# Two graph-attention layers: the loop of the first layer by tiles instead of pairs, with one turn of lag between engines, and the spilled edges' scores on VectorE

## What was changed

The block of constants and weights loses its barrier: its parts become functions at the head of each engine's stream in the main block, x's first rows are loaded first, and the edge rows' store follows the loads. The loop of the first layer goes by tiles, its stages one turn apart; folds come in two halves. There are five gather buffers (four before), three sets of diagonals (two), two product tiles (one). The products with the three spilled slots are fused on VectorE with the scale and the sum that ScalarE did. In the second layer, TensorE's weighted sum, ScalarE's copy and VectorE's finish of a tile come a turn later.

```diff
-    GR, ER, HR = 4, 6, 8
+    GR, ER, HR, DR = 5, 6, 8, 3
     LEAD = 5
+    AHEAD = 2 * LEAD
...
-            for t in range(T):                       # lists_tensor
-                (transposes, weighted sum of t)
+            for t in range(T + 1):
                 if t + 1 < T:
                     edge_scores(t + 1)
+                if t >= 1:
+                    weighted(t - 1)
+                if t < T:
+                    transposes(t)
...
+            for t in range(T + 1):                   # lists_scalar
+                if t >= 1:
+                    copy_weights(t - 1)
+                if t < T:
+                    own_weights(t)
...
-        early = [1 + 3 * t // 2 for t in range(2 * LEAD)]
+        early = [1, 2, 4, 5, 6, 8, 9, 10, 12, 13]
+        LAST = T + 12
...
+                for t in range(-2, LAST):            # TensorE, first layer
+                    if t + 2 < T:
+                        owners(t + 2)
+                    scan = t + AHEAD + 1
+                    if AHEAD <= scan < T:
+                        folds(scan, 0, PIECES // 2)
...
+                    if 0 <= t - 4 < T:
+                        weighted(t - 4)
+                    if t % 2 and 0 <= t - 9 < T:
+                        second.tensor_tr(pe, (t - 9) // 2)
+                    if t % 2 == 0 and 0 <= t - 10 < T:
+                        second.tensor_pr(pe, (t - 10) // 2)
+                    if AHEAD <= scan < T:
+                        folds(scan, PIECES // 2, PIECES)
+                    pair = (t + AHEAD - 3) // 2
+                    if t % 2 and LEAD <= pair < PAIRS:
+                        offsets(off_ps, pair, 1)
...
-                    act.wait_ge(s_prod, 2 * t + 2)
-                    for s in range(SLOTS):
-                        last = nc.scalar.activation(prod[:, s, :], prod[:, s, :], ACT.Copy, scale=G[q][:, s, RN:RN + 1],
+                    act.wait_ge(s_prod, (1 + C) * t + 1)
+                    for s in range(K):
+                        last = nc.scalar.activation(prod[p][:, s, :], prod[p][:, s, :], ACT.Copy, scale=G[q][:, s, RN:RN + 1],
                                                     accum_out=score[p][:, s:s + 1])
...
+                for t in range(-1, LAST):            # ScalarE, first layer
+                    if t + 1 < T:
+                        copy_owners(t + 1)
+                    if t % 2 and 0 <= t - 11 < T:
+                        second.scalar_rows(act, (t - 11) // 2)
+                    if t % 2 == 0 and 0 <= t - 10 < T:
+                        second.scalar_hT(act, (t - 10) // 2)
+                    if t % 2 and 0 <= t - 7 < T:
+                        second.scalar_root(act, (t - 7) // 2)
+                    if 0 <= t - 2 < T:
+                        weights(t - 2)
+                    if t % 2 == 0 and 0 <= t - 8 < T:
+                        second.scalar_h(act, (t - 8) // 2)
...
-                    nc.vector.tensor_tensor(prod[:, K:SLOTS, :], G[q][:, K:SLOTS, 0:D], Esb[t % ER][:, :, 0:D],
-                                            ALU.mult).then_inc(s_prod, 1)
+                    for c in range(C):
+                        nc.vector.scalar_tensor_tensor(out=prod[p][:, K + c, :], in0=G[q][:, K + c, 0:D],
+                                                       scalar=G[q][:, K + c, RN:RN + 1], in1=Esb[t % ER][:, c, 0:D],
+                                                       op0=ALU.mult, op1=ALU.mult,
+                                                       accum_out=score[p][:, K + c:K + c + 1]).then_inc(s_prod, 1)
...
+                for t in range(-1, LAST):            # VectorE, first layer
+                    if t % 2 == 0 and 0 <= t - 8 < T:
+                        second.vector_stats(dve, link, (t - 8) // 2)
+                    if 0 <= t - 3 < T:
+                        spill_weights(t - 3)
+                    if 0 <= t - 1 < T:
+                        products(t - 1)
+                    pair = (t + AHEAD - 4) // 2
+                    if t % 2 == 0 and LEAD <= pair < PAIRS:
+                        offsets(off_ps, pair, 1)
+                    if 2 <= t + 3 < T:
+                        owner_mask(t + 3)
+                    if AHEAD <= t + AHEAD < T:
+                        extract(t + AHEAD)
+                    if t + 1 < T:
+                        select(t + 1)
+                    if 0 <= t - 5 < T:
+                        finish(t - 5)
...
```

More of the change, by code:

```diff
@@ L142, in adjacency_layers @@
         hT = [take(TB * D).rearrange("p (s c) -> p s c", s=TB) for _ in range(2)]
[L143 to L147, removed]
+        assert pos[0] <= g_at + GR * SLOTS * ROW
+        prod = [sb(f"prod{p}", [P, SLOTS, D]) for p in range(2)]
+        qksq = [prod[p][:, 0:2 * TB, :] for p in range(2)]
+        wraw = prod[0][:, 0:3, :].rearrange("p s c -> p (s c)")
+        diag = [sb(f"diag{p}", [P, K, D]) for p in range(DR)]
         W = [sb(f"W{p}", [P, C, P]) for p in range(2)]
@@ L197, in load_piece @@
             sp.dma_start(ring_i[m % RING], adj_t[t, :, f * PIECE:(f + 1) * PIECE]).then_inc(s_adj[m % RING], 16)
[L199 to L282, removed]
@@ new lines, in loads_sync, with load_x @@
+        def loads_sync(sp):
+            def load_x(b):
+                sp.dma_start(res[:, 8 * b:8 * b + 8, :], x_t[:, 8 * b:8 * b + 8, :]).then_inc(s_x[b], 16)
+            load_x(0)
+            for k, m in enumerate((wq, wk, w)):
+                sp.dma_start(wraw[:, k * D:(k + 1) * D], m).then_inc(s_w, 16)
+            sp.dma_start(avec[:, 0:1], a_vec[D:2 * D].rearrange("(p o) -> p o", o=1)).then_inc(s_w, 16)
+            sp.dma_start(avec[:, 1:2], a_vec[0:D].rearrange("(p o) -> p o", o=1)).then_inc(s_w, 16)
+            sp.dma_start(bcol[:, :], b_w.rearrange("(p o) -> p o", o=1)).then_inc(s_w, 16)
+            sp.dma_start(brow[:, 0:D], b_w.rearrange("(o p) -> o p", o=1)).then_inc(s_w, 16)
+            sp.dma_start(brow[:, D:D + 1], b_a.rearrange("(o p) -> o p", o=1)).then_inc(s_w, 16)
+            for b in range(1, 4):
+                load_x(b)
+            for m in range(RING):
+                load_piece(sp, m)
+            for b in range(4, 8):
+                load_x(b)
+            sp.wait_ge(s_edged, 1)
+            for p, tab in enumerate((tab0, tab1)):
+                sp.dma_start(tab[0:1, :], edge_row[:, p, :]).then_inc(s_edge, 16)
@@ new lines, in constants_gpsimd @@
+        def constants_gpsimd(pool):
+            link = Chain(pool, s_cpool)
+            link(nc.gpsimd.memset(ident[:, :], 0.0))
+            nc.gpsimd.affine_select(out=ident[:, :], in_=ident[:, :], compare_op=ALU.not_equal,
+                                    fill=1.0, base=0, pattern=[[-1, P]], channel_multiplier=1).then_inc(s_const, 1)
+            nc.gpsimd.memset(ones[:, :], 1.0).then_inc(s_const, 1)
+            nc.gpsimd.memset(ones16[:, :], 1.0).then_inc(s_const, 1)
+            nc.gpsimd.iota(word_at[:, :], [[0, 2], [1, HALF]], base=0, channel_multiplier=0,
+                           allow_small_or_imprecise_dtypes=True).then_inc(s_const, 1)
+            link(nc.gpsimd.memset(below[:, :], 0.0))
+            nc.gpsimd.affine_select(out=below[:, :], in_=below[:, :], compare_op=ALU.is_ge,
+                                    fill=1.0, base=0, pattern=[[-1, P]], channel_multiplier=1).then_inc(s_const, 1)
+            nc.gpsimd.iota(iota[:, :], [[1, EDGES]], base=0, channel_multiplier=0,
+                           allow_small_or_imprecise_dtypes=True).then_inc(s_const, 1)
+            nc.gpsimd.iota(edge_at[:, :], [[P, C]], base=K, channel_multiplier=1,
+                           allow_small_or_imprecise_dtypes=True).then_inc(s_const, 1)
+            nc.gpsimd.iota(code0[:, :, :, :], [[0, 2], [HALF, 2], [0, TOP]], base=1 - EXP0 * WORDS,
+                           channel_multiplier=0, allow_small_or_imprecise_dtypes=True).then_inc(s_const, 1)
+            nc.gpsimd.iota(own_code[:, :], [[P, T]], base=1, channel_multiplier=1,
+                           allow_small_or_imprecise_dtypes=True).then_inc(s_const, 1)
+            nc.gpsimd.iota(owner[:, :, ID], [[0, T]], base=0, channel_multiplier=1,
+                           allow_small_or_imprecise_dtypes=True).then_inc(s_const, 1)
@@ new lines, in adjacency_layers, with weights_tensor @@
+        CONSTANTS = 10
+        def weights_tensor(pe):
+            pe.wait_ge(s_const, 2)
+            pe.wait_ge(s_w, 128)
+            nc.tensor.transpose(ps[3][:, 0:D], wraw[:, 0:D], ident[:, :])
+            nc.tensor.transpose(ps[3][:, D:2 * D], wraw[:, D:2 * D], ident[:, :])
+            nc.tensor.matmul(ps[3][:, 2 * D:3 * D], wraw[:, D:2 * D], wraw[:, 0:D], start=True, stop=True).then_inc(s_wt, 1)
+            nc.tensor.transpose(ps[7][:, 0:D], wraw[:, 2 * D:3 * D], ident[:, :])
+            nc.tensor.matmul(ps[7][:, D:D + 2], wraw[:, 2 * D:3 * D], avec[:, :], start=True, stop=True)
+            nc.tensor.matmul(ps[7][:, 2 * D:3 * D], ones[0:1, :], brow[0:1, 0:D], start=True, stop=True)
+            pe.wait_ge(s_asum, 1)
```

(211 more changed lines are left out.)

81 lines of the change are left out of this document (43 added, 38 removed).

## The program it belongs to

```python
h = relu(layernorm(x))
Q, K = cos_normalize(h @ Wq.T), cos_normalize(h @ Wk.T)
att = softmax(where(adj > 0, K @ Q.T, NEG))            # first layer
prop = where(any(adj, axis=1), att @ h, h)
x = x + 0.5 * prop + 0.5 * h
h = relu(layernorm(x))                                  # second layer
g = h @ W.T + b_W
e = leaky(g @ a1 [:, None] + g @ a2 [None, :] + b_a)    # slope 0.2
x = x + softmax(where(adj > 0, e, NEG)) @ g
```

## Where the time went without the edit

| what | value |
|---|---|
| time, median of three | 1773.98 us |
| profiled execution, its span | 1771.93 us, 1770.1 us |
| busy: TensorE, VectorE, ScalarE, GpSimd | 1052.4, 1013.4, 714.7, 1143.1 us |
| HBM read, written | 349.51 MB, 12.72 MB |
| GpSimd gathers, L779 (first layer) and L415 (second) | 576 each, 968 and 951 ns |
| chain that ended last | GpSimd 37%, issue 21%, TensorE 18%, VectorE 11%, ScalarE 9% |
| VectorE's wait at the barrier of the first block | 20.9 us |

### Its profile

One profiled execution on the slowest core, in us unless ns is written; L12 is line 12 of the kernel. 1 busy time (PEld: TensorE's weight loads), 2 busy tenths in 40 slices (PEclk: granted clock), 3 DMA queues, 4 the chain that ended last, 5 costly groups with the idle time before them and its releaser, 6 DMA issues.

```text
span 1770.1 us, 19479 instructions
## 1 busy us (share of the span) xinstructions
PE 1052.4 (59%) x4937; PEld 792.8 (45%) x4937; DVE 1013.4 (57%) x4044; ACT 714.7 (40%) x2594; POOL 1143.1 (65%) x1200
## 2 busy tenths in 40 slices
PE   2976666767677676776644335555555554555455
PEld 1644344444445454454444234444444444444444
DVE  2886477767777768768665334444444444444443
ACT  2542245545555546546567522222222222222222
POOL 0224666665666666666667647777777777777775
PEclk9988688888887888877867666666666666666666
DMA  7999999999999999999622212222222222222221
GB/s 242 382 366 342 388 377 379 370 356 377 370 364 369 361 354 370 369 354 366 220 52 58 52 43 59 59 60 59 59 58 59 61 59 59 60 60 59 59 60 44
DMA packets 109406, 363.63 MB, mean 205 GB/s; under 512 B 24933, under 2 KB 58088, under 8 KB 76520
## 3 DMA queue, kind: packets, MB, share of 16 engines
q1 hardware_dynamic: 55272, 277.05, 39.5%
q0 software_dynamic: 36864, 76.75, 18.8%
q10 hardware_dynamic: 17152, 8.52, 1.8%
HBM read 349.51 MB, written 12.72 MB: 205 GB/s over the span
## 4 chain that ended last, share of the span: by engine, by line
POOL 37%; issue 21%; PE 18%; DVE 11%; ACT 9%; DMA 3%; POOLq 0%; ACTq 0%; DVEq 0%
POOL arena L415 31%; PE ps L849 8%; PE ps L820 6%; ACT prod L933 5%; POOL arena L779 4%; DMA arena<-in_adj_dram 3%; ACT diag L943 2%; DVE prod L1131 2%; PE ps L837 1%; DVE R L1113 1%; DVE R L1112 1%; POOL res L766 1%; POOL arena L765 1%; DVE prod L1133 1%; DVE top L1047 1%
## 5 line engine op out<-in xcount | busy, mean ns | idle before, releaser
L779 POOL DMA_INDIRECT arena<-tab,idx_all x576 | 557.4, 968 | 288.7 <-issue 166.1
L415 POOL DMA_INDIRECT arena<-tab,idx_all x576 | 547.8, 951 | 198.3 <-issue 175.2
L820 PE MATMUL ps<-arena,fold 128*128 128x512 fp8e4 x1024 | 278.7, 427 | 21.0 <-DMA arena<-in_adj_dram 21.0
L849 PE MATMUL ps<-arena,diag 128*128 128x130 f32 x768 | 149.9, 367 | 187.8 <-issue 141.2
L462 ACT ACTIVATE arena<-arena,negm 128x390 f32<-128x390 f32 x64 | 39.7, 621 | 547.4 <-DVE negm L518 547.4
L451 PE MATMUL ps<-arena,diag 128*128 128x130 f32 x768 | 189.9, 437 | 90.4 <-ACT diag L465 90.4
L933 ACT ACTIVATE prod<-prod,arena 128x128 f32<-128x128 f32 x576 | 222.5, 389 | 36.9 <-DVE prod L1133 36.9
L849 PEld LDWEIGHTS ps<-arena,diag 128*128 128x128 f32 x768 | 135.1, 269 | 207.5 <-issue 193.1
L451 PEld LDWEIGHTS ps<-arena,diag 128*128 128x128 f32 x768 | 170.7, 332 | 115.0 <-ACT diag L465 115.0
L442 PE MATMUL ps<-ident,arena 128*128 128x128 f32 x192 | 54.8, 419 | 257.8 <-ACT arena L462 257.8
L488 DVE TENSOR_SCALAR share<-ps,none_all 128x1 f32<-128x1 f32 x64 | 14.0, 219 | 331.9 <-PE ps L451 331.9
(11 more groups left out here) (167 smaller groups left out, 1928.5 us busy)
## 6 DMA issues: line engine op xcount, KB each, us to landing
arena<-in_adj_dram SPq DMA_DIRECT2D x256, 1024.0 KB, 11.7
arena<-tab,idx_all POOLq DMA_INDIRECT x1152, 2.6
tab<-arena ACTq DMA_DIRECT2D x16, 260.0 KB, 14.0
tab<-tw ACTq DMA_DIRECT2D x32, 130.0 KB, 12.2
res<-in_x_dram SPq DMA_DIRECT2D x8, 512.0 KB, 7.2
out_dram<-arena SPq DMA_DIRECT2D x64, 64.0 KB, 1.6
prod<-in_L_gnn_Wq_dram SPq DMA_DIRECT2D x1, 64.0 KB
prod<-in_L_gnn_Wk_dram SPq DMA_DIRECT2D x1, 64.0 KB
```

The source lines that it names most:

```text
L415: pool.indirect_dma_start(out=G[q][:, s, :], out_offset=None, in_=tab1, in_offset=bass.IndirectOffsetOnAxis(ap=idx_all[:, t, s:s + 1], axi ...
L779: pool.indirect_dma_start(out=G[q][:, s, :], out_offset=None, in_=tab0, in_offset=bass.IndirectOffsetOnAxis(ap=idx_all[:, t, s:s + 1], axi ...
L820: last = nc.tensor.matmul(keys_ps[t % 2], fold[:, PIECE_BITS * f + b, :], ring8[m % RING][:, b * WORDS:(b + 1) * WORDS], start=False, stop ...
L849: last = nc.tensor.matmul(pv_ps[p][:, 0:ROW], lhs, G[q][:, s, :], start=s == 0, stop=s == SLOTS - 1)
```

## Measured

New time over old: 0.9574, so faster.

The changed kernel takes 1695.94 us against 1772.23 us (medians of eight runs each), a ratio of 0.9574 with a 95% interval of 0.9553 to 0.9595: 4.3% faster, some 76 us where 18 were forecast and below the range.

A forecast was written before the change was run, and what follows sets the result against it. The prediction took the DMA engines to bound the first layer's loop and GpSimd the second layer, leaving gains at the edges: 8, 5, 3 and about 2 us, about 18 us in sum, giving 1756 us, range 1738 to 1772.

The forecast's parts named there:

- The first layer's loop is bounded by the DMA engines, not by an engine order: First layer's loop, 165 to 870 us: the DMA engines' busy share of 0.98 and 0.97 was taken as its limit.
- a sum of the two queues' busy times: First layer, per tile: 10.6 us of adjacency and 2.6 us of gathers, about 13.2 us together, against a pace of 13.4.
- Smaller turns, a third diagonal buffer and a fifth gather buffer remove no byte: First layer's loop: these parts of the change leave the bytes to be moved as they were.
- The start: Between 20 and 45 us, about 9 us idle: without the barrier, folds start before the ring is full, gaining 8 us.
- Steadier half-tile folds: First layer's loop: they may lift the DMA share by one point over 705 us, gaining 5 us.
- the remaining gathers: After the adjacency: 33 gathers took 47 us where 1.256 us each make 41; a gain of 3 us was counted.
- the drain: At the edges of the kernel: a shorter drain was to gain about 2 us.
- The rival, one more tile left to gather: At the adjacency's end, with a starved ring: about 11 us and 1% of 705 us lost, near 1785 us; slower 0.06.
- the moved scores gain nothing: Spilled slots' scores, ScalarE to VectorE: neither is on the path, being busy 174 and 252 of 355 us.
- the second layer stays with GpSimd: Second layer: 574 gathers in 721 us, 1.256 us each, back to back; the new order touches nothing there.
- The direction: Whole kernel: chances 0.78 faster, 0.16 within 0.5%, 0.06 slower.

## Review

### Why the prediction was wrong

- **Main cause, which the prediction missed.** The first layer's loop was not bounded by the DMA engines before the change but by a ring of two engines, VectorE and TensorE. At the head of each pair's turn VectorE waited for the offsets of a later pair (the running counts that place spilled edges in the shared slots), a product that TensorE issues as the last thing of its previous turn, behind a fold and the weighted sums. The second of these sums waited for weights that VectorE itself makes late in that turn: 46 of 48 weighted sums started 0.09 to 0.11 us after such weights were ready, and 0.95 us or more after ScalarE's. The wait for offsets was 161 us in 25 pairs, and a turn of two tiles took 26.9 us. The offsets are needed only three turns later. With only this read moved later in the kernel before (with a PSUM bank for it, and without a wait of TensorE ahead of these products, where it had stood idle for 3.9 us in the whole run), the kernel took 1721.4 us, 50 of the 76 us, ratio 0.9702 (0.9676 to 0.9727).
- **The step that failed: "The first layer's loop is bounded by the DMA engines, not by an engine order", read from their busy share of 0.98 and 0.97.** The same bytes later moved at a share of 1.01 and 388 to 397 GB/s, where the loop before had 358 to 367. The prediction backed the share with a sum of the two queues' busy times, 13.2 us a tile against a pace of 13.4. That sum is no lower bound: the same reckoning from the changed kernel's queues (277 MB in 41.3% of 1695 us, 76.75 MB in 18.1%) gives 13.0 us a tile, and that loop ran at 12.4. With half of the adjacency's bytes the loop before kept 13.5 us a tile, at a share of 0.83 (with slower gathers in it) and 207 GB/s. Two rows of the trace before spoke against the step: TensorE waited 5.4 us for adjacency pieces in 660 us, and the adjacency was 4.9% of the loop's chain. The Trainium skill, "Perfetto Trace Analysis", section Identifying the Most-Contended Engine, says that occupancy misleads for DMA because there are sixteen engines, and that throughput against the peak is to be used instead. The trace agrees: between the two kernels the share rose from 0.98 to 1.01, the throughput from 367 to 397 GB/s. That 367 was short of the limit shows only beside the 397.
- **"Smaller turns, a third diagonal buffer and a fifth gather buffer remove no byte" was true and beside the point.** No byte went, and the loop's share of the gain came by letting the same bytes flow. After the change the adjacency is 84% of the loop's chain and the folds wait 163 us for pieces. That the transfer is now the limit is not shown: with half of its bytes, and slower gathers, the changed loop kept 12.4 us a tile.
- **The start, in the sum at 8 us, was worth 16.5.** The changed kernel with its barrier put back took 1712.46 us against 1695.94. The idle share of one stretch, 20 to 45 us, gave 9 us; what counts is when the next piece is issued, 46.8 us before and 31.1 us after, 15.7 us apart.
- **Steadier half-tile folds, in the sum at 5 us, stood for the whole loop,** which gave 45 us in the last fold's time with the offsets' read alone. After the folds end, the remaining gathers take 10.5 us less (3 in the sum, though the prediction's own figures, 47 us where 41 would do, differ by 6), the drain 2.6 us more (2 less expected), and the second layer 4.5 us less. Of these, the read moved alone gave 5.2 us in the gathers and nothing in the second layer. Everything but the read and the start, that is the tiles, the lags, the buffers and the second layer's order, was worth 9 us: 1721.4 us with the read moved alone against 1712.46 with the whole change but its start. What of that belongs to the fifth gather buffer or the third set of diagonals was not tried. The rival, one more tile left to gather, did not come: 102 gathers remained after the last fold before, 98 after.
- **Right in the outcome: the moved scores gain nothing.** Alone in the kernel before they gave a ratio of 1.001 (0.9997 to 1.0024); with them back on ScalarE the changed kernel took 1694.15 us. The reason, that ScalarE at 174 and VectorE at 252 of 355 us busy are both off the path, held for ScalarE alone: VectorE was in the ring, and apart from its wait for offsets it waited 1 us in 660. Right too: the second layer stays with GpSimd, 1.256 us a gather before and 1.247 after.
- **The direction was right, partly by luck.** The start alone would have made the kernel faster, as forecast, but 50 of the 76 us came from a loop that the prediction held to be at its limit. The range left no room for a loop that runs faster with the same bytes.

### What to carry to other kernels

Before a stretch is called bounded by DMA, look at what the consumer of the data waits for: if the folds do not wait for the pieces, the pieces do not set the pace, whatever the busy share. In a loop that is pipelined across engines, look for values that are fetched at the head of a turn although they are needed turns later; one such read coupled the whole turns of two engines here, one of them busy only 71% of the time. Moving it is a small edit, and it gave 50 us where the whole change without its new start gave 59. And where a chain shows "issue" ahead of an instruction, look in the timeline for what ended just before it started: here this was VectorE's work, not the ScalarE work that the chain named.

### What was not expected of the hardware

- The DMA busy share can read above one (1.06 between 20 and 45 us, at 384 GB/s), and at 0.97 to 0.98 the loop could still gain 8% of throughput: from 367 to 397 GB/s and from 358 to 388.
- The same 76.75 MB of gathers kept their queue busy 18.8% of the span before, and 34.0% with half of the adjacency, when more slots were empty and these all read one row. The median landing rose from 2.6 to 3.4 us. The adjacency's transfer is not the reason: between 1100 and 1700 us, in the second layer, where no adjacency streams, the share of the DMA engines is 0.41 instead of 0.27 at the same 58 to 59 GB/s. That the shared row is the reason was not tried by itself.
- VectorE's fused multiply and accumulate of 128 columns took 0.35 us and 0.08 us for the read of the sum, against 0.39 and 0.19 on ScalarE; moving three of nine of them was worth nothing measurable in either kernel.
